# The first half's cell state moved to PSUM, with a new order of seeds and matmuls

### What does this kernel compute?

```python
xW = einsum('ntd,dk->ntk', x, Wx) + b          # N, T, D, H = 8, 256, 256, 256
def step(carry, xw_t):
    prev_h, prev_c = carry
    a = xw_t + prev_h @ Wh
    i = sigmoid(a[:, :H]); f = sigmoid(a[:, H:2*H])
    o = sigmoid(a[:, 2*H:3*H]); g = tanh(a[:, 3*H:])
    next_c = f * prev_c + i * g
    next_h = o * tanh(next_c)
    return (next_h, next_c), next_h
out = x + hs                                   # h starts as cond, c as zero
```

### What was edited?

The state tile in SBUF goes. The first half's scan now writes, and its product and tanh read, the last 24 columns of PSUM bank 0. The banks are dealt out anew: f of the first half in bank 0, f of the second in bank 1, i and g of the first half in bank 2; the others stay. In mid step ScalarE seeds only bank 2 for the next step. Banks 0 and 1 are seeded by a copy of their own at the end of the step, ahead of the copy for banks 3 to 5, and signal it with a semaphore. TensorE multiplies i and g of the first output half by the first half of h before it waits for that semaphore and multiplies f of both halves. The states are set to zero after the first projection has been copied out of those banks, and the start waits are changed to suit.

```diff
@@ -35,7 +35,7 @@
     STEP = 2 * BANKS * N
     assert D == HID and NC == 2 and T % BLOCK == 0
 
-    PLACE = {(F, 0): 0, (I, 0): 2, (G, 0): 3, (F, 1): 4, (I, 1): 6, (G, 1): 7, (O, 0): 8, (O, 1): 10}
+    PLACE = {(F, 0): 0, (F, 1): 2, (I, 0): 4, (G, 0): 5, (I, 1): 6, (G, 1): 7, (O, 0): 8, (O, 1): 10}
 
     GAIN = {I: 1.0, F: 1.0, O: 1.0, G: 2.0}
 
@@ -86,8 +86,6 @@
         o_gate = sb("o_gate", [P, NC, N])
 
         scan = sb("scan", [P, NC, 2, 3 * N])
-
-        states = sb("states", [P, 3 * N])
         tanh_c = sb("tanh_c", [P, NC, N])
 
         gates_ps = ctx.enter_context(nc.psum_tensor("gates_ps", [P, BANKS, 512], F32))
@@ -108,8 +106,10 @@
             flat = scan[:, c, :, :].rearrange("p k e -> p (k e)")
             return flat[:, 2:2 + 2 * (3 * N - 2)].rearrange("p (g e) -> p g e", g=2)[:, :, 0:3 * N - 2:3]
 
+
+
         def states_of(c):
-            return (states[:, :], turn_ps[:, 512 - 3 * N:512])[c]
+            return (gates_ps[:, 0, 512 - 3 * N:512], turn_ps[:, 512 - 3 * N:512])[c]
 
         def c_of(c):
             return states_of(c).rearrange("p (n e) -> p e n", e=3)[:, 2, :]
@@ -152,6 +152,7 @@
         piece_go = sem("piece_go")
         piece_done = sem("piece_done")
         xproj_ready = sem("xproj_ready")
+        f_seeded = sem("f_seeded")
         seeded = sem("seeded")
         f_done = [sem(f"f_done{c}") for c in range(NC)]
         ig_done = [sem(f"ig_done{c}") for c in range(NC)]
@@ -280,15 +281,16 @@
                         last = nc.scalar.copy(hist_last[:, c, :, at:at + BODY], h[:, c, :, :].rearrange("p t n -> p n t"))
                 last.then_inc(hist_ready, 1)
 
-            early, late = slice(0, 3), slice(3, BANKS)
+
+            early, both_f, late = slice(2, 3), slice(0, 2), slice(3, BANKS)
 
             def forget(t, c):
                 act.wait_ge(f_done[c], t + 1)
-                nc.scalar.activation(f_gate[:, c:c + 1, :], preact(t, 2 * c, 1), ACT.Sigmoid).then_inc(f_ready[c], 1)
+                nc.scalar.activation(f_gate[:, c:c + 1, :], preact(t, c, 1), ACT.Sigmoid).then_inc(f_ready[c], 1)
 
             def enter(t, c):
                 act.wait_ge(ig_done[c], t + 1)
-                nc.scalar.activation(i_and_g(c), preact(t, 2 * c + 1, 2), ACT.Sigmoid).then_inc(scan_ready[c], 1)
+                nc.scalar.activation(i_and_g(c), preact(t, 2 + c, 2), ACT.Sigmoid).then_inc(scan_ready[c], 1)
 
             def output(t, c):
                 act.wait_ge(o_done[c], t + 1)
@@ -299,8 +301,8 @@
                 return nc.scalar.activation(tanh_c[:, c, :], c_of(c), ACT.Tanh)
 
 
-            act.wait_ge(zeros_set, 1)
-            nc.scalar.activation(o_gate[:, 0, :], states[:, 0:N], ACT.Sigmoid)
+            act.wait_ge(zeros_set, 8)
+            nc.scalar.activation(o_gate[:, 0, :], h[:, 0, 0, :], ACT.Sigmoid)
             act.wait_ge(bias_set, 2)
             act.wait_ge(pads_set, 3)
             for m in BY_ACT:
@@ -310,6 +312,8 @@
                 nc.scalar.activation(xproj_first[:, :, at:at + N],
                                      first_ps[m][:, 0:FIRST * N].rearrange("p (t n) -> p t n", n=N), ACT.Identity,
                                      bias=bias[:, m:m + 1], scale=GAIN[q]).then_inc(xproj_ready, NC)
+            act.wait_ge(zeros_set, 8 + NC)
+            seed(0, both_f).then_inc(f_seeded, 1)
             seed(0, early)
             seed(0, late).then_inc(seeded, 1)
             for t in range(T):
@@ -326,6 +330,7 @@
                 output(t, 1)
                 cell(t, 1).then_inc(factors_ready[1], 1)
                 if t + 1 < T:
+                    seed(t + 1, both_f).then_inc(f_seeded, 1)
                     seed(t + 1, late).then_inc(seeded, 1)
             keep_h(T // BODY - 1)
             act.wait_ge(last_ready, 1)
@@ -390,7 +395,6 @@
                 hidden(0)
                 hidden(1)
 
-            nc.vector.memset(states[:, :], 0.0).then_inc(zeros_set, 1)
             for c in range(NC):
                 nc.vector.memset(scan_by(c)[:, 0, :], 0.0).then_inc(zeros_set, 1)
                 nc.vector.memset(scan_by(c)[:, 1, :], 2.0).then_inc(zeros_set, 1)
@@ -412,13 +416,15 @@
                                   turn_ps[:, H_AT:H_AT + NC * P].rearrange("p (c q i) -> p c q i", c=NC, q=NQ)
                                   ).then_inc(xT_set, 1)
             dve.wait_ge(bias_set, 2)
-            dve.wait_ge(zeros_set, 9)
+            dve.wait_ge(zeros_set, 8)
             dve.wait_ge(pads_set, 3)
             for m in BY_DVE:
                 copy_proj(FIRST_ORDER.index(m) + 1, m, xproj_first, first_ps[m][:, 0:FIRST * N]).then_inc(xproj_ready, NC)
             dve.wait_ge(xT_set, 1)
-            nc.vector.memset(states_of(1), 0.0).then_inc(zeros_set, 1)
-            dve.wait_ge(zeros_set, 10)
+            dve.wait_ge(xproj_ready, BLOCK)
+            for c in range(NC):
+                nc.vector.memset(states_of(c), 0.0).then_inc(zeros_set, 1)
+            dve.wait_ge(zeros_set, 8 + NC)
             dve.wait_ge(wh_loaded, 16 * NC)
             nc.vector.tensor_scalar(wh[:, :, G * HID:4 * HID], wh[:, :, G * HID:4 * HID], 2.0, None, ALU.mult
                                     ).then_inc(wh_scaled, 1)
@@ -461,9 +467,11 @@
                 one = (z, z + 1)
 
                 pe.wait_ge(h_ready[0], t + (s + 1))
-                for q in (F, I, G):
+                for q in (I, G):
                     recur(0, q, 0)
-                recur(0, F, 1)
+                pe.wait_ge(f_seeded, t + (s + 1))
+                for c in range(NC):
+                    recur(0, F, c)
                 pe.wait_ge(h_ready[1], t + (s + 1))
                 recur(1, F, 0, *one).then_inc(f_done[0], 1)
                 recur(1, I, 0, *one)
```

### What did one profiled run look like?

How to read it: one execution, slowest core, us unless ns; L and a number is a source line. 1 busy time by engine, 2 the same in 40 slices (tenths; PEclk the granted TensorE clock), 3 DMA queues, 4 the chain that set the end, 5 groups by cost and what they waited for, 6 DMA issues and landing times.

```text
span 487.8 us, 72963 instructions
## 1 busy us (share of the span) xinstructions
PE 473.6 (97%) x33339; PEld 412.3 (85%) x33339; DVE 316.6 (65%) x1733; ACT 351.5 (72%) x2693; POOL 100.3 (21%) x410
## 2 busy tenths in 40 slices
PE   8689999999999999999999999999999999999995
PEld 7578888888888888888888888888888888888884
DVE  1456666666666676666767666676766667666664
ACT  1357777777777777777777777777777777777774
POOL 5011212221122211222122121222212222121120
PEclk9979999999999999999999999999999999999998
DMA  5000001000000000000000000000000000000000
GB/s 199 8 9 10 13 13 18 10 9 10 9 9 11 9 11 9 10 10 9 11 9 10 9 9 10 10 10 11 10 10 10 9 9 9 10 1 8 12 5 16
DMA packets 41183, 7.17 MB, mean 15 GB/s; under 512 B 40125, under 2 KB 40621, under 8 KB 41133
## 3 DMA queue, kind: packets, MB, share of 16 engines
q1 hardware_dynamic: 40612, 5.07, 6.7%
q10 hardware_dynamic: 520, 1.66, 1.0%
HBM read 4.60 MB, written 2.10 MB: 14 GB/s over the span
## 4 chain that ended last, share of the span: by engine, by line
PE 93%; DMA 2%; ACT 2%; issue 1%; DVE 0%; ACTq 0%; SPq 0%; DVEq 0%
PE gates_ps L453 71%; PE proj_ps L486 21%; DMA x_rows<-in_x_dram 1%; DMA wx<-in_L_cond_Wx_dram 1%; ACT tanh_c L299 0%; ACT scan L291 0%; ACTq L253 0%; ACT hist L277 0%; DVE h L383 0%; PE gates_ps L517 0%; ACT f_gate L287 0%; ACT o_gate L295 0%; ACT xproj_first L310 0%; ACT gates_ps L266 0%; PE turn_ps L446 0%
## 5 line engine op out<-in xcount | busy, mean ns | idle before, releaser
L453 PEld LDWEIGHTS gates_ps<-h,wh 128*32 128x32 f32 x32768 | 324.7, 109 | 55.9 <-DVE h L383 49.0
L453 PE MATMUL gates_ps<-h,wh 128*32 128x32 f32 (+1 forms) x32768 | 353.6, 193 | 6.7 <-issue 4.7
L287 ACT ACTIVATE f_gate<-gates_ps 128x8 f32<-128x8 f32 x512 | 90.7, 177 | 102.2 <-PE gates_ps L453 102.2
L241 POOL COPY wx_piece<-wx 128x128 f32<-128x128 f32 x256 | 78.1, 305 | 343.8 <-DVE h L383 343.0
L486 PE MATMUL proj_ps<-xT,wx_piece 128*128 128x128 f32 x512 | 125.6, 327 | 0.0
L371 DVE TENSOR_TENSOR scan<-f_gate,states 128x8 f32<-128x8 f32 x256 | 44.0, 172 | 98.7 <-ACT f_gate L287 98.6
L291 ACT ACTIVATE scan<-gates_ps 128x16 f32<-128x16 f32 x512 | 98.8, 193 | 3.8 <-PE gates_ps L453 0.2
L383 DVE TENSOR_TENSOR h<-o_gate,tanh_c 128x8 f32<-128x8 f32 x512 | 85.9, 168 | 24.1 <-ACT o_gate L295 0.2
L266 ACT COPY gates_ps<-xproj 128x48 f32<-128x48 f32 x472 | 96.9, 205 | 0.0
L486 PEld LDWEIGHTS proj_ps<-xT,wx_piece 128*128 128x128 f32 x512 | 76.5, 188 | 10.5
L375 DVE TENSOR_TENSOR_SCAN turn_ps<-scan 128x24 f32<-128x24 f32 x256 | 55.5, 217 | 22.8 <-ACT scan L291 0.8
(11 more groups left out here) (52 smaller groups left out, 60.9 us busy)
## 6 DMA issues: line engine op xcount, KB each, us to landing
rows<-in_x_dram SPq DMA_DIRECT2D x240, 8.0 KB, 1.7
out_dram<-rows SPq DMA_DIRECT2D x240, 8.0 KB
wx<-in_L_cond_Wx_dram ACTq DMA_DIRECT2D x2, 512.0 KB, 5.1
wh<-in_L_cond_Wh_dram ACTq DMA_DIRECT2D x1, 512.0 KB, 6.3
wh<-in_L_cond_Wh_dram SPq DMA_DIRECT2D x1, 512.0 KB, 4.6
rows<-in_x_dram SPq DMA_DIRECT2D x16, 2.0 KB
out_dram<-rows SPq DMA_DIRECT2D x16, 2.0 KB
rows<-in_x_dram SPq DMA_DIRECT2D x16, 6.0 KB
```

The lines of the kernel that those rows point to most:

```text
L241: copied = nc.gpsimd.tensor_copy(wx_piece[t % BODY][:, :], wx[:, c, P * m:P * (m + 1)])
L287: nc.scalar.activation(f_gate[:, c:c + 1, :], preact(t, 2 * c, 1), ACT.Sigmoid).then_inc(f_ready[c], 1)
L453: last = nc.tensor.matmul(gates_ps[U * a:U * (a + 1), bank, at:at + N * (z1 - z0)], wh[:, c, col:col + U], h[:, c, z0:z1, :].rearrange("p ...
```

### How fast was the old version?

| | |
|---|---|
| median of three runs | 490.62 us |
| the profiled execution's own time | 489.64 us |
| its span in the profile | 487.8 us |
| TensorE matmul busy | 473.6 us (97%) |
| TensorE weight load busy | 412.3 us (85%) |
| ScalarE busy | 351.5 us (72%) |
| VectorE busy | 316.6 us (65%) |
| GpSimd busy | 100.3 us (21%) |
| granted TensorE clock, mean | 0.99 |

### What was expected?

The first half's recurrence chain was taken to bound the kernel: 57 ns less over 256 steps is 14.6 us, which would give 476 us; with a quarter to a third lost to a seed stall, 480 us, range 475 to 489.

### Faster or slower?

Slower: a run takes 0.59% more time than it did.

The changed kernel took 492.65 us (median of 10 runs, 491.69 to 493.81), the kernel before 489.77 us beside it (487.92 to 491.03): ratio 1.0059, 95% interval 1.0043 to 1.0075. It is slower, by 0.6%.

A forecast was written before the change was run, and what follows sets the result against it.

The forecast's parts named there:

- the first half's chain sets the step of the kernel before: Whole step: f of the first half, f times c, scan, tanh, output gates, h, matmuls set the time; no size.
- the stall would be 0 to 0.04 us: TensorE waiting for the f seed after i and g: 0 to 0.04 us a step, 0 to 10 us in all.
- The arrival of the seed: Late f seed reaching TensorE: 0.16 us into the next step, 0.22 once the chain brings that step 0.057 us forward.
- the 16 passes of i and g: TensorE at the step's start: 16 weight loads take an estimated 0.21 us, from nine in 0.12 us.
- the quarter to a third of the gain: Share of the gain from 57 ns a step (14.6 us over 256 steps) taken as lost to the seed stall.
- the state in PSUM saves 57 ns: First half's chain, per step: product 32 ns less, scan 10 more, tanh 35 less; 14.6 us over 256 steps.
- the late seed has slack: ScalarE's late seed at the end of the step: comes 0.1 us later and still has slack.
- the rest costs nothing: TensorE's matmuls: their number and columns are unchanged by the change.
- The strongest rival named in the forecast: f seed reaches TensorE 0.09 us later than reckoned: 0.03 us net loss per step, 498 us; slower overall had 0.13.

### Why was the prediction wrong?

The forecast was 480 us, faster; measured were 492.65 us against 489.77, a ratio of 1.0059. Times inside a step are given here from its first weight load. A pass is one weight load with its matmul.

**The main cause.** The seed of f (ScalarE's copy of the projected input into f's banks), put behind tanh of the second half on ScalarE, comes too late. In the changed kernel the 16th and last weight load for i and g starts at 107 ns, and the first load for f at 177, where an even pace gives 119. Of these 58 ns of stall 45 arrive at f's sigmoid (648 against 603 ns into the step). The chain behind f's sigmoid (f times c, scan, tanh, output gate, h) did become 30 ns shorter (1159 against 1189 ns). That leaves some 15 ns a step; the median step grew by 13, which is 3.3 us in 256 steps, and measured were 2.9. With this one seed moved between the two output gates, and all else of the change kept, the kernel took 483.99 us, 1.1% faster than the one before. With the seed left late and the state alone put back in SBUF it took 493.57 us, and its step is the changed kernel's within 1 ns. So in the changed kernel the step is a loop: from f's sigmoid to the second tanh 1018 ns, to the start of the seed's copy 74, to the first load for f 245, to the next f's sigmoid 471. The first half's state isn't in it.

**That the first half's chain sets the step of the kernel before: right.** The rival, that the second half's h sets it and a shorter first half is worth nothing, seemed borne out when the f seed was put directly ahead of the second tanh: 490.80 us with the state in PSUM, 491.00 with it in SBUF. But there the seed itself delayed tanh by some 26 ns, and TensorE's first load for the second h waited until 320 ns into the step. With the seed between the output gates the state in PSUM gives 483.99 us and the state in SBUF 490.14. The second half is close behind, though. The first load that needs its h starts at 262 ns in the kernel before. It starts at 291 in the fastest kernel, where that costs about 4 ns, and at 320 with the seed ahead of the second tanh, where it costs about 31 (f's sigmoid at 603, 607 and 634 ns).

**That the stall would be 0 to 0.04 us: wrong, and it decided the sign.** The arrival of the seed was about right: forecast 0.16 us into the step and up to 0.22 if the step came forward, measured 0.177, of which 0.052 lie behind the end of the copy (forecast 0.05). What failed was the other side, that TensorE would need 0.21 us for the 16 passes of i and g. It needs 0.107 to 0.119. The 0.21 was scaled up from nine weight loads in 0.12 us. The row with nine loads is this one, of a view of the kernel before that was cut at 252.60:

```profile
252.54 0.17 PEld L453 LDWEIGHTS gates_ps<-h,wh 128*32 128x32 f32 x9 [0.19 <-DVE h L383]
```

Nine loads had begun in 0.06 us, about 7 ns apart, and their lengths of 0.11 us overlap; no row has 0.12 us for them. The stretch that a view is cut to is not how long its group lasts. With the right pace the same sum says that the seed is 0.04 us late in a step that doesn't come forward at all, and 0.1 us late if it does by 57 ns. The forecast's own terms gave at most 0.01 us of stall; neither its 0.04 nor the quarter to a third of the gain that it took as lost was worked out, and measured, the stall took more than the whole gain (45 ns against 30). And since a later f delays the second tanh and so the next seed by as much, the loop had to be summed as a path of its own.

**That the state in PSUM saves 57 ns: half.** It saves 28 to 30 ns behind f's sigmoid: 1158 to 1160 against 1187 to 1190 ns, in three pairs of kernels that differ in the state alone, and in the changed kernel against the one before. Tanh gives what was forecast, 213 to 177 ns, and the output gate starts 45 ns sooner behind tanh's start (73 ns, was 118), but that gate is itself 12 ns longer (172, was 160). The scan costs 9 more, as forecast. The product gives 6 (172 to 166), not 32. The other half's 140 ns were not the price of a state in PSUM: that product runs right behind the first half's scan, and it became 158 ns when that scan wrote to PSUM, though its own operands never moved, and was 140 again when the state went back. Why the length follows the scan ahead isn't shown. On tanh, the Trainium skill, in "VectorE: DVE Perf Modes", section on the TRN2 errata, gives ScalarE a fixed 172 cycles from PSUM and 224 from SBUF at 1.2 GHz, which is an estimated 43 ns less. The trace has 36 less. The same table of the Trainium skill gives VectorE more fixed cycles from PSUM (120) than from SBUF (58). The product, which had both operands in SBUF before and has one in each now, went the other way, from 172 to 166 ns, and here the measurement decides.

**Why the seed of f left mid step at all.** The forecast took this as given. In the kernel before, the copy that seeds f runs from 929 to 1135 ns into the step and the first half's scan from 1020 to 1228, so with the state in f's bank the two would overlap. In one step:

```profile
251.68 0.21 ACT L266 COPY gates_ps<-xproj 128x48 f32<-128x48 f32 x1
251.77 0.21 DVE L375 TENSOR_TENSOR_SCAN states<-scan 128x24 f32<-128x24 f32 x1
```

The Trainium skill, "PSUM — Partial Sum Buffer", section on bank collisions, says that two engines may not touch one bank in the same 32 partitions at once, reads included. No kernel here let the two overlap. This is a likely reason why the change pays with a later seed, but no reason why it had to be as late as it was: between the output gates is late enough.

**That the late seed has slack, and that the rest costs nothing: right.** The copy for the other banks ends 0.25 us into the step in the changed kernel, and the first load that needs it starts at 0.59. With the seed of f in time and the state in SBUF, the new order and banks take 490.14 us, ratio 1.0001.

The strongest rival named in the forecast had the right cause, a seed too late for f, but took it to be slow matmuls into a bank that ScalarE has just written, and gave 498 us. The changed kernel shows no such wait: its first load for f starts 52 ns behind the end of the copy, as the forecast had reckoned.

### What carries over to other kernels?

When a change makes one link shorter and moves a feeder later, sum the feeder's loop as a path of its own: from the instruction ahead of it in its engine's queue, round to that instruction in the next step. Put such a feeder where its engine waits anyway, here between two output gates (483.99 us), not ahead of the second half's tanh (490.80) or behind it (492.65). The length of an instruction's twin in the other half is its price only if what runs ahead of it on its engine is the same too. And take the pace of overlapping instructions from their starts.

### What did the runs show of the hardware that I had not expected?

- The length of a short instruction on VectorE can depend on the one ahead: the same product of 8 values a partition took 140 ns behind a scan into SBUF and 158 behind a scan into PSUM.
- On ScalarE the next instruction started well before the last one ended. Behind a seed copy of 32 values, 192 to 205 ns long, it started 108 ns after the copy's start, both ahead of the second tanh and between the output gates.
- Weight loads of 32 columns, about 110 ns long, start about 7 ns apart at the start of a step; over the 128 loads of a step the starts are 9 ns apart (0 to 1153 ns). The matmuls fall behind at first: the 32nd load starts at 234 ns, the 32nd matmul at 264. A short stall of the loads was partly absorbed: stalls of 58 and 29 ns moved f's sigmoid by 45 and 17, 12 to 13 less each. That the loads' lead over the matmuls absorbs it is likely, but not shown.
